# Two PSUM operands in the last layer, and one block of lookahead in two dense stages of a four-layer graph network

## The edit

In the attention, the row of numbers 0 to 127 that `select` compares is copied once to PSUM and read from there; ScalarE takes the exponential of a group twice, once into the ring as before and once into PSUM, and `messages` reads the PSUM copy. Both go to a PSUM bank that was unused. In `gcn_dense` the hidden values get a second buffer, and TensorE does the W1 product of block b + 1 ahead of the W2 product of block b. In `project("hyp")` the staging and the copy of the transpose run two blocks ahead and the row scaling one block ahead, each behind the subtraction of the block in hand.

```diff
@@ gcn_dense
+            hid = [stage, tout_flat[:, 0:2 * BW].rearrange("p (h w) -> p h w", w=BW)]
...
-                    with pe.Fori(0, NB) as b:
-
+                    def first_product(b):
                         pe.wait_ge(sem("h1r"), b + 1)
...
+                    def one(it, u, more):
+                        b = it * 2 + u
+                        if more:
+                            first_product(b + 1)
                         pe.wait_ge(sem("h1r"), b + 2)
                         pe.wait_ge(sem("projused"), b + 1)
...
-                                                        stage[:, h, t * P:(t + 1) * P], W2s[:, h, :],
+                                                        hid[u][:, h, t * P:(t + 1) * P], W2s[:, h, :],
...
+                    first_product(0)
+                    peeled(pe, one)
...
-                    act.sem_inc(sem("proj"), 1)
-                    hidden(0)
+                    act.sem_inc(sem("proj"), 2)
+                    hidden(0, 0)
@@ project, ScalarE
-                        if more:
+                        if kind == "hyp" and not isinstance(it, int):
+                            stage_block(b + 2, u)
+                        if kind != "hyp" and more:
                             stage_block(b + 1, 1 - u)
...
                     stage_block(0, 0)
+                    if kind == "hyp":
+                        stage_block(1, 1)
@@ project, VectorE
-                        if kind != "rel" and more:
+                        if kind == "att" and more:
                             xT_block(b + 1, 1 - u)
...
                             nc.vector.tensor_tensor(tiles(xblk[:, u, :]), tiles(tout[:, u, 0:BW]),
                                                     split_parts[u][:, 0, :, :], ALU.subtract
                                                     ).then_inc(sem("rest"), 1)
+                            if more:
+                                rows_out(it + u, 1 - u)
+                            if not isinstance(it, int):
+                                xT_block(b + 2, u)
                             low_part(b, u)
...
                     xT_block(0, 0)
+                    if kind == "hyp":
+                        xT_block(1, 1)
+                        rows_out(0, 0)
@@ attention_pass
-            T_BANK, N_BANK, S_BANK, A_BANK, X_BANK, O_BANK, Y_BANK = 0, 1, 2, 4, 5, 6, 7
+            T_BANK, N_BANK, S_BANK, E_BANK, A_BANK, X_BANK, O_BANK, Y_BANK = range(8)
...
+            exps = psum[:, E_BANK, 0:K * HEADS].rearrange("p (k h) -> p k h", h=HEADS)
+            numbers = psum[:, E_BANK, P:P + WIN]
...
-                        nc.scalar.activation(ring[:, u, :, D:ROW5], heads(elog), ACT.Exp
-                                             ).then_inc(sem("ex"), 1)
+                        nc.scalar.activation(ring[:, u, :, D:ROW5], heads(elog), ACT.Exp)
+                        nc.scalar.activation(exps, heads(elog), ACT.Exp).then_inc(sem("ex"), 1)
...
-                            sel_of[u], iota_row[:, :].unsqueeze(1).to_broadcast([P, K, WIN]),
+                            sel_of[u], numbers.unsqueeze(1).to_broadcast([P, K, WIN]),
...
-                            ring[:, u, :, D:ROW5].unsqueeze(3).to_broadcast([P, K, HEADS, CH]),
+                            exps.unsqueeze(3).to_broadcast([P, K, HEADS, CH]),
...
+                    c(nc.vector.tensor_copy(numbers, iota_row[:, :]))
                     select(0, 0)
```

More of the change, by code:

```diff
@@ L1498, in _, with hidden @@
                                 last = nc.tensor.matmul(psum[:, 4 + t // 4, (t % 4) * P:(t % 4 + 1) * P],
-                                                        stage[:, h, t * P:(t + 1) * P], W2s[:, h, :],
+                                                        hid[u][:, h, t * P:(t + 1) * P], W2s[:, h, :],
                                                         start=(h == 0), stop=(h == 1))
                         last.then_inc(sem("proj"), 1)
+                    first_product(0)
+                    peeled(pe, one)
                 @block.scalar
                 def _(act):
-                    def hidden(b):
+                    def hidden(b, u):
                         act.wait_ge(sem("h1"), b + 1)
@@ L1508, in hidden @@
                         for h in range(2):
-                            last = nc.scalar.activation(stage[:, h, :], pblk(h), ACT.Relu)
+                            last = nc.scalar.activation(hid[u][:, h, :], pblk(h), ACT.Relu)
                         last.then_inc(sem("h1r"), 1)
@@ L1514, in one @@
                         if more:
-                            hidden(b + 1)
+                            hidden(b + 1, 1 - u)
                         act.wait_ge(sem("projused"), b + 2)
@@ L1538, in rows_out @@
                     def rows_out(it, u):
-                        dve.wait_ge(sem("proj"), it * 2 + (u + 2))
+                        dve.wait_ge(sem("proj"), it * 2 + (u + 3))
                         dve.wait_ge(sem(f"tstored{u}"), it * 16 + 16)
@@ L1874, in low_part, with rows_out @@
                                                 ).then_inc(sem("parts"), 1)
+                    def rows_out(it, u):
+                        dve.wait_ge(sem("proj"), it * 2 + (u + 1))
+                        dve.wait_ge(sem(f"tstored{u}"), it * 16 + 16)
+                        for t in range(BT):
+                            ins = nc.vector.scalar_tensor_tensor(
+                                out=tout[:, u, t * P:(t + 1) * P], in0=pblk(2)[:, t * P:(t + 1) * P],
+                                scalar=rown[:, 1, bass.ds(it * (2 * BT) + (u * BT + t), 1)], in1=bhyp[:, :],
+                                op0=ALU.mult, op1=ALU.add)
+                        ins.then_inc(sem("tB"), 1)
                     def one(it, u, more):
                         b = it * 2 + u
-                        if kind != "rel" and more:
+                        if kind == "att" and more:
                             xT_block(b + 1, 1 - u)
@@ L1892, in one @@
                         if kind == "hyp":
[L1893 to L1900, removed]
                             dve.wait_ge(sem("hi"), b + 1)
```

## The program it belongs to

```python
# layer 0 (gcn):  relu(A (x W1)) W2 summed over edges again, A = weighted edge sum
h = spmm(edge_row, edge_col, edge_val, x @ W1); h = relu(h)
out = spmm(edge_row, edge_col, edge_val, h @ W2)
# layer 1 (rel):  8 relation types, proj = einsum('ni,rio->nro', h, W), edge sum, relu
# layer 2 (hyp):  logmap0(x) @ W + b, weighted edge sum, relu, expmap0, relu
# layer 3 (att):  8 heads of 16
xp = (x @ W).reshape(N, H, C)
e = leaky_relu(a_src[src] + a_dst[dst], 0.2)
ex = exp(e - segment_max(e, dst)[dst])
alpha = ex / (segment_sum(ex, dst)[dst] + 1e-16)
out = segment_sum(xp[src] * alpha[:, :, None], dst) + bias
```

## Baseline

| what | value |
|---|---|
| time, median of 3 runs | 10709.2 us |
| profiled execution, its span | 10738.19 us, 10736.3 us |
| busy: TensorE, VectorE, ScalarE, GpSimd | 71%, 59%, 24%, 56% |
| stretch of the attention, 8335 to 10590 us: TensorE, VectorE, ScalarE, GpSimd busy | 1478.0, 1415.8, 874.8, 1752.8 us of 2255 |
| attention gathers on GpSimd (L469, att_table) | 1592, mean 1101 ns; idle ahead of them 501.9 us |
| gathers of the second layer on GpSimd (L469, rel_table) | 1568, mean 947 ns |
| `messages` (L2347), `select` (L2223), each 128x1024 f32 | 197 of 1229 ns, 198 of 1225 to 1226 ns |
| 128x128 f32 VectorE products with one PSUM operand (L2305, L2309); sum with none (L2319) | 292 and 281 ns; 284 ns |
| VectorE waiting for `ex` (before L2347), ScalarE waiting for gathers (L2146) | 192.7 us, 473.1 us |
| ScalarE exponential, 128x64 (one at 9500.11 us) | 0.26 us |
| first dense stage: W1 product, relu (two halves), W2 product of one block | 3.17, 1.73, 3.39 us |
| third projection: transposes, W product, copy of the transpose, row scaling of one block | 1.76, 2.59, 1.09, 1.90 us |

### Profiler output for the unedited kernel

One profiled execution on the slowest core, in us unless ns is written; L12 is line 12 of the kernel. 1 busy time (PEld: TensorE's weight loads), 2 busy tenths in 40 slices (PEclk: granted clock), 3 DMA queues, 4 the chain that ended last, 5 costly groups with the idle time before them and its releaser, 6 DMA issues. The chain is left out here.

```text
span 10736.3 us, 276718 instructions
## 1 busy us (share of the span) xinstructions
PE 7576.0 (71%) x88297; PEld 6758.4 (63%) x88297; DVE 6296.0 (59%) x21526; ACT 2627.2 (24%) x7283; POOL 6018.7 (56%) x5927
## 2 busy tenths in 40 slices
PE   5884999997999996733333334799992566666665
PEld 4884988995898896333333333688881455555553
DVE  7995666664666666311111116677776566666666
ACT  2552222222222222200000002111111333333333
POOL 1332555552555552277777770577760777777773
PEclk7887999998999998855555556899996566666565
DMA  1004555553555555522212223455552222222223
GB/s 40 0 0 125 132 132 130 133 134 109 130 132 131 128 133 128 200 52 52 52 52 52 52 53 88 130 144 146 146 134 73 46 50 49 50 49 50 49 50 69
DMA packets 906850, 968.13 MB, mean 90 GB/s; under 512 B 141573, under 2 KB 801261, under 8 KB 906413
## 3 DMA queue, kind: packets, MB, share of 16 engines
q1 hardware_dynamic: 721094, 574.77, 18.9%
q0 software_dynamic: 185216, 386.21, 17.3%
q10 hardware_dynamic: 487, 6.55, 0.2%
HBM read 838.94 MB, written 134.46 MB: 91 GB/s over the span
## 5 line engine op out<-in xcount | busy, mean ns | idle before, releaser
L469 POOL DMA_INDIRECT ring<-att_table,idx x1592 | 1752.8, 1101 | 501.9 <-issue 468.6
L469 POOL DMA_INDIRECT ring<-rel_table,idx x1568 | 1485.0, 947 | 486.8 <-issue 477.5
L534 PE MATMUL psum<-sel,ring 128*128 128x128 f32 x3136 | 726.1, 425 | 1264.9 <-DMA ring<-rel_table,idx 1264.9
L1160 PE MATMUL psum<-state,ring 128*128 128x128 bf16 x24420 | 1519.1, 220 | 45.3 <-DVE ring L1107 38.0
L1114 DVE TENSOR_SCALAR state<-iota_row,state 128x128 f32<-128x128 f32 x5684 | 1530.3, 348 | 0.0
L534 PEld LDWEIGHTS psum<-sel,ring 128*128 128x128 f32 x3136 | 678.4, 328 | 1313.1 <-issue 1313.1
L1160 PEld LDWEIGHTS psum<-state,ring 128*128 128x128 bf16 x24420 | 1381.7, 98 | 157.2 <-issue 60.3
L1093 POOL DMA_INDIRECT ring<-gcn_table,idx x812 | 780.5, 961 | 760.4 <-ACT idx L1138 636.6
L1093 POOL DMA_INDIRECT ring<-rows,idx x812 | 776.1, 956 | 747.7 <-ACT idx L1138 623.9
L1107 DVE TENSOR_SCALAR ring<-state,iota_col 128x640 bf16<-128x640 bf16 x1628 | 575.5, 395 | 945.5 <-DMA state<-drow 917.7
L1174 PE MATMUL psum<-state 64*128 64x128 f32 x16240 | 1126.3, 282 | 0.1
(11 more groups left out here) (404 smaller groups left out, 13425.4 us busy)
## 6 DMA issues: line engine op xcount, KB each, us to landing
state<-xparts SPq DMA_DIRECT2D x1207, 192.0 KB
state<-drow SPq DMA_DIRECT2D x814, 160.0 KB
rel_table<-tout SPq DMA_DIRECT2D x98, 512.0 KB, 2.6
state<-srow SPq DMA_DIRECT2D x393, 96.0 KB
ring<-rows SPq DMA_DIRECT2D x70, 448.0 KB
ring<-att_table,idx POOLq DMA_INDIRECT x1592
ring<-rel_table,idx POOLq DMA_INDIRECT x1568
xparts<-state SPq DMA_DIRECT2D x35, 672.0 KB, 3.6
```

Source lines behind the costliest of these rows:

```text
L469: pool.indirect_dma_start(out=ring[:, u, k, 0:width], out_offset=None, in_=table, in_offset=bass.IndirectOffsetOnAxis(ap=idx[:, u, k:k + 1 ...
L534: last = nc.tensor.matmul(psum[:, u % 2, 0:WIN], ring[:, u, k, 0:D], sel[:, u % 2, k, :], start=(k == 0), stop=(k == K - 1))
L1160: last = nc.tensor.matmul(rowsP[v][:, j * P:(j + 1) * P], reach[v][:, t, j * P:(j + 1) * P], xwin[v][:, t, i, :], start=(t + i == 0), stop ...
```

## Expected

The prediction took the attention to be bounded by GpSimd, nearly all of it issue time. From 10709 us it subtracted 215 (attention), 18 (first dense stage) and 34 (third projection) to reach 10442 us, range 10390 to 10535.

## Measured

The kernel now needs 2.7% less time.

The changed kernel takes 10428.84 us (median of 8 runs, 10419.49 to 10435.51) against 10718.08 us before (8 runs, 10706.45 to 10722.41): 289 us less, a ratio of 0.9732 with a 95% interval of 0.9721 to 0.9743. The profiled executions took 10738.19 us before and 10432.31 us after.

A forecast was written before the change was run, and what follows sets the result against it.

The forecast's parts named there:

- GpSimd bounds, and two SBUF inputs hold it: Attention: gathers and idle time fill 2255 us; long gathers meet VectorE's two-SBUF-input instructions, surplus 250 us; one PSUM input ends it.
- VectorE's own instructions gain nothing: Attention: a PSUM operand does not shorten VectorE's instructions; 128x128 takes 281 to 292 ns with one, 284 ns without.
- 215 of the 250 us: Attention: of the gathers' 250 us surplus over their median time, 215 us were expected to be saved.
- the discount: Attention: 215 us taken, not 250; second exponential of 0.26 us, loop of 9.6 us a group near GpSimd's 10.1, longer idx-slot waits.
- First dense stage 18 us: First dense stage: W1 product ahead removes TensorE's relu wait; block from 8.21 to 6.8 us, 13 x 1.4 = 18 us.
- Third projection 34 us: Third projection: transposes no longer wait for the previous block's split; block from 10.38 to 7.7 us, 13 x 2.6 = 34 us.
- the three terms: Expected savings: attention 215 us, first dense stage 18 us, third projection 34 us.
- The way to the other side: Attention: GpSimd not freed, 196 groups delayed 0.26 us, longer PSUM reads outweigh dense gains; about 10735 us; slower by over 0.2%: 0.02.

## Review

### Why the prediction was right

**The main cause.** The attention was as long as GpSimd took to issue 1592 gathers, and 250 us of that were gathers standing still while VectorE read two inputs from SBUF. With one input of both large instructions in PSUM the gathers' mean fell from 1101 to 945 ns and the stretch from 2254.7 to 2008.5 us: 246 of the 306 us that the profiled executions differ by. With the same instructions and the two copies in SBUF instead, the kernel took 10695.93 us against 10428.84 us with them in PSUM (the kernel before, measured beside each, took 10729.32 and 10718.08 us), and GpSimd's 2254.5 us were back.

**GpSimd bounds, and two SBUF inputs hold it: right.** This was read from one gather of 1.66 us in a timeline and from a mean far above the median. Setting all gathers beside all instructions shows it in full: 371 of the 374 long ones started inside one of the two, and each ended 0.80 to 0.83 us after it, which the prediction had called just after. The prediction spoke of the two engines shutting each other out, and that holds too: 12 gathers that began in the first 44 ns of `messages` were not held, and there VectorE waited, for up to 74 ns. The Trainium skill, page "SBUF — State Buffer", section "Who interferes with whom", states that a VectorE instruction with two SBUF inputs contends with a GpSimd instruction that reads SBUF, that its second input comes through a read interface that the two share, and that one with at most one SBUF input (outside the two-port modes) does not contend. The traces agree: held until the instruction ends with two inputs in SBUF, and not one of the 393 gathers that start during the two instructions is long with one input in PSUM. Which of a gather's own accesses it is that waits, no run here tells.

**VectorE's own instructions gain nothing: right.** `messages` went from a mean of 1229 to 1221 ns, `select` stayed at 1225 ns. The profit lies on another engine than the one whose operands were moved.

**215 of the 250 us: too low, 246 came.** The step that failed was the discount. It put the loop of sums, merge, transposes, exponential and messages at 9.6 us a group, close to GpSimd's new 10.1, and expected waits for index slots to grow. They did not: idle time ahead of the gathers that ScalarE's index copies ended was 33.2 us before and 30.2 us after. The loop had room: ScalarE, which stages each group's logits, had waited 473.1 us for gathers before and still waits 213.8 us for them after. Nor did the second exponential cost anything: with it, and both copies in SBUF, GpSimd took 2254.5 us where the kernel before, with one exponential, took 2254.7 us.

**First dense stage 18 us: too low, 23 came.** The idea, W1 products ahead so that TensorE need not wait for the relu, was right; the term was mis-sized, and in both directions. A block took 8.21 us in the stretch that was read, but 108.4 / 13 = 8.34 us over the stage; and afterwards 80.5 / 13 = 6.19 us, not 6.8. The 6.8 summed the two products as 3.17 + 3.39 us and added 0.2 us for a handover; the products took 3.17 and 3.29 us, and in the trace each W2 product begins before the W1 product ahead of it has ended (2543.46 against 2543.62 us). That makes 28 us over 13 blocks. The prediction left out the longer start, in which two W1 products now precede the first W2 product: with TensorE at a mean granted clock of 0.71 there, it took 5 of them back, and the whole stage went from 130.1 to 107.3 us.

**Third projection 34 us: right, 33 came.** The loop was named in the right order, transposes and product, row scaling, copy; it took 7.57 us in a block from the middle of the stage, where 7.7 had been summed.

**The sum.** 10442 us was predicted and 10428.84 us measured. That they are only 13 us apart is partly luck. In the traces the three terms come to 246 + 23 + 33 = 302 us for a forecast of 267, which is 35 us too low. By the medians the gain is 289 us, 13 us less than the terms; in the traces, too, the third layer's edge pass and the projection behind it, whose code is the same, took 13 us longer. And the forecast was counted from 10709 us, the median of 3 runs, where the median of 8 is 10718 us. With the attention put back and the lookahead alone kept, the kernel took 10681.12 us, 48 us less than the 10729.32 us of the kernel before measured beside it, where the prediction had 18 + 34 = 52 us for the two dense stages. The profiled execution before was 20 us above its median, the one after 3 us; in which stage those 20 us lay was not found.

**The way to the other side** (the PSUM operand does not free GpSimd, PSUM reads are longer, and the second exponential delays every group) did not happen in any of its three parts.

### What to carry to other kernels

When one engine's issue time fills a stretch, compare the mean of its instruction with its median; a mean well above it can mean that some of them stand and wait for something, and the timeline at one of the long ones tells for what. If it is a long VectorE instruction with two SBUF inputs, a small operand (a row of constants, a table of weights, broadcast) may be moved to PSUM, even at the price of computing it twice on an engine with time to spare; count the gain on GpSimd, not on VectorE. A stage that splits, stores or converts block b before it starts block b + 1 pays that chain once a block: with the next product ahead of it, only the engines' own loop is left, after a longer start. Measure such a stage from end to end, and not only from block to block: here 28 us between blocks were 23 us of the stage.

### What the runs showed of the hardware

Whichever of the two comes first makes the other wait. A gather that began 45 ns or more after a VectorE instruction with both inputs in SBUF, and over 0.2 us before its end, was held. It ended 0.80 to 0.83 us after that instruction in every one of 1395 cases, in the kernel before and in four others in which one or both instructions read SBUF alone; so a gather that starts just after VectorE takes up to 1998 ns and one that starts near the end little more than 944. In the 32 cases in which a gather began 0 to 44 ns after such an instruction, the gather took its usual time and VectorE's instruction up to 1300 ns instead of 1226, as here in the kernel before:

```profile
8689.79 1.30 DVE L2347 TENSOR_TENSOR ring<-ring 128x1024 f32<-128x1024 f32 x1 [1.18 <-ACT ring L2169]
8689.83 0.94 POOL L469 DMA_INDIRECT ring<-att_table,idx  x1 [0.30 <-issue]
```

In those five kernels 58 of the VectorE instructions that read SBUF alone took over 1228 ns, each beside a gather that began between 26 ns before it and 44 ns after. That adds up to less than 1 us in any of the kernels, and the medians lie between 1221 and 1226 ns in all of them. With one input in PSUM none of the two took more than 1226 ns.

An exponential of 128x64 took 209 ns into PSUM and 256 ns into the ring in SBUF in the same kernel. Not all of the difference is the memory: the ring's eight numbers of an edge lie apart from the next edge's, and into an SBUF buffer of its own, without such gaps, the same exponential took 239 ns.
